# Two-pass graph layer: the own-feature products of block rows 4 to 7 are computed in block rows 0 to 2 and kept on the chip

### What does this kernel compute?

```
deg     = clip(sum(adj, axis=1) + 1, 1)
h_neigh = (adj @ X + X) / deg
z       = concat([X, h_neigh]) @ W + b
out     = relu(z) / max(norm(relu(z)), 1e-12)
x       = layernorm(X + out)
...
for k in range(2):
    x = tanh(concat([adj @ x, x]) @ W1[k])
x = layernorm(x_before + x)
```

### Which lines change?

For rows 7, 6, 5 and 4 the own products are computed ahead. `OWN_STEPS` says where: row 7's features are turned in row 0, step 5, and weighed with `w_self` in steps 6 and 7, four tiles each; row 6's follow in steps 8, 9 and 10 of row 0, row 5's in steps 8 to 10 of row 1, row 4's in steps 8 to 10 of row 2. ACT copies each of the three fills of `ps_epi` two steps after its first place: the turned features to `featT`, the products to `own_w`, which lies in the memory of `y_high`. In row 3, steps 4 to 7, DVE adds the bias to the upper own products (`bias_own`). The tiles of rows 4 to 7 are then weighed with three products, and `drain` adds the own products from `own_w`. Rows 0 to 3 are treated as before. The four transfers of `w_self` come first and have a semaphore of their own; the other 14 small transfers follow one place later.

```diff
-USES_1 = 1 + TB
-EPI_END = USES_1 * (NB - 1) + 1 + TB // 2
+OWN_STEPS = {7: (0, 5), 6: (0, 8), 5: (1, 8), 4: (2, 8)}
...
+        own_w = nc.alloc_sbuf_tensor_at("own_w", [P, 4, TB, P], F32, offset=y_high_at)
...
-                            for dst, src_ap in weights[3 * (k - 1):3 * k]:
-                                sp.dma_start(dst, src_ap).then_inc(weights_landed, 16)
+                                for dst, src_ap in weights[0:4]:
+                                    sp.dma_start(dst, src_ap).then_inc(own_weights_landed, 16)
+                            else:
+                                for dst, src_ap in weights[3 * k - 2:3 * k + 1]:
+                                    sp.dma_start(dst, src_ap).then_inc(weights_landed, 16)
...
+            def save_early(J, n):
+
+                act.wait_ge(epi_filled, USE["own", J, n])
+                into = featT[:, :] if n == 0 else own_w[:, J - 4, 4 * (n - 1):4 * n, :].rearrange("p t c -> p (t c)")
+                act.activation(into, ps_epi[:, :], ACT.Copy).then_inc(epi_drained, 1)
...
-                    if s == STEPS - 1:
+                    for row, (at, step) in OWN_STEPS.items():
+                        if at == J and 2 <= s - step < 5:
+                            save_early(row, s - step - 2)
+                    if s == STEPS - 1 and J not in OWN_STEPS:
                         save_own(J)
...
+            def weigh_early(J, half):
+
+                pe.wait_ge(own_weights_landed, OWN_WEIGHTS)
+                pe.wait_ge(epi_drained, USE["own", J, 1 + half] - 1)
+                for t in range(4):
+                    tile = 4 * half + t
+                    mm = pe.matmul(ps_epi[:, t * P:(t + 1) * P], featT[:, tile // 2 * P:(tile // 2 + 1) * P],
+                                   w_self[:, tile % 2], start=True, stop=True, skip_group_check=True)
+                mm.then_inc(epi_filled, 1)
...
                 pe.wait_ge(weights_landed, WEIGHTS)
+                pe.wait_ge(own_weights_landed, OWN_WEIGHTS)
...
-                weigh(ps_epi, t, 1, ONE, 3 * D)
+                weigh(ps_epi, t, 1, ONE[1:] if J in OWN_STEPS else ONE, 3 * D)
...
-                    if s == TURN_STEP:
+                    for row, (at, step) in OWN_STEPS.items():
+                        if at == J and s == step:
+                            turn(row)
+                        elif at == J and 0 < s - step < 3:
+                            weigh_early(row, s - step - 1)
+                    if s == TURN_STEP and J not in OWN_STEPS:
                         turn(J)
...
-                weigh(banks[pair % 2], 2 * pair, 2, ONE, 3 * D)
+                weigh(banks[pair % 2], 2 * pair, 2, ONE[1:], 3 * D)
...
+                if J in OWN_STEPS:
+                    own = own_w[:, J - 4]
+                    dve.wait_ge(own_biased, len(OWN_STEPS))
+                    for n in range(count):
+                        t = first + n
+                        dve.tensor_tensor(z[:, t * D:(t + 1) * D], ps[:, n, D:2 * D], own[:, t, D:2 * D],
+                                          ALU.add).then_inc(biased, 1)
+                    dve.tensor_copy(tiles(zpart[:, J, cols]), ps[:, :, 2 * D:3 * D])
+                    dve.wait_ge(biased, J * TB + first + count)
+                    for n in range(count):
+                        t = first + n
+                        ins = dve.scalar_tensor_tensor(z[:, t * D:(t + 1) * D], z[:, t * D:(t + 1) * D], rdeg[:, t:t + 1],
+                                                       own[:, t, 0:D], ALU.mult, ALU.add)
+                    ins.then_inc(epi_drained, 1)
+                    return
...
+            def bias_own(J):
+
+                dve.wait_ge(epi_drained, USE["own", J, 2])
+                top = own_w[:, J - 4, :, 0:D]
+                dve.tensor_tensor(top, top, bias[:, :].unsqueeze(1).to_broadcast([P, TB, D]), ALU.add).then_inc(own_biased, 1)
...
+                        if J == 3 and s in (4, 5, 6, 7):
+                            bias_own(11 - s)
```

More of the change, by code:

```diff
@@ L156, with bank_uses @@
 HIGH_PARTS = 0xFFFFF000
-USES_1 = 1 + TB
-EPI_END = USES_1 * (NB - 1) + 1 + TB // 2
 TURN_STEP = 12
+OWN_STEPS = {7: (0, 5), 6: (0, 8), 5: (1, 8), 4: (2, 8)}
+def bank_uses():
+    uses, count = {}, 0
+    for row in range(NB):
+        if row > 0:
+            for t in range(TB):
+                count += 1
+                uses["tile", row - 1, t] = count
+        for J, (at, step) in OWN_STEPS.items():
+            if at == row:
+                for n in range(3):
+                    count += 1
+                    uses["own", J, n] = count
+        if row not in OWN_STEPS:
+            count += 1
+            uses["turn", row] = count
+    return uses, count
+USE, EPI_ROWS = bank_uses()
+EPI_END = EPI_ROWS + TB // 2
 LN_EPS = 1e-5
@@ L197, in gnn_kernel @@
         row_bytes = TB * P * 4
+        y_high_at = place()
         y_high = sb("y_high", [P, 4, TB, P], F32R)
+        own_w = nc.alloc_sbuf_tensor_at("own_w", [P, 4, TB, P], F32, offset=y_high_at)
         y_mid = over("y_mid", feats_at[1] + 2 * row_bytes, [P, 2, TB, P])
@@ L287, in gnn_kernel @@
         weights_landed = sem("weights_landed")
+        own_weights_landed = sem("own_weights_landed")
+        own_biased = sem("own_biased")
         raw_landed = [sem(f"raw_landed{u}") for u in range(4)]
@@ L382, in gnn_kernel @@
         CONSTS = 3
-        WEIGHTS = 16 * 18
+        WEIGHTS = 16 * 14
+        OWN_WEIGHTS = 16 * 4
         GC = [22, 5, 12]
@@ L487, in save_acc @@
                         act.wait_ge(y_pair_ready, J - 4)
-                    act.wait_ge(epi_drained, USES_1 * J)
+                    act.wait_ge(epi_drained, USE["tile", J - 1, TB - 1])
                 for g in range(GROUPS):
@@ L493, in save_own @@
             def save_own(J):
-                act.wait_ge(epi_filled, USES_1 * J + 1)
+                act.wait_ge(epi_filled, USE["turn", J])
                 act.activation(featT[:, :], ps_epi[:, :], ACT.Copy).then_inc(epi_drained, 1)
+            def save_early(J, n):
+                act.wait_ge(epi_filled, USE["own", J, n])
+                into = featT[:, :] if n == 0 else own_w[:, J - 4, 4 * (n - 1):4 * n, :].rearrange("p t c -> p (t c)")
+                act.activation(into, ps_epi[:, :], ACT.Copy).then_inc(epi_drained, 1)
             for J in range(NB):
@@ L676, in turn @@
             def turn(J):
+                use = USE["own", J, 0] if J in OWN_STEPS else USE["turn", J]
                 pe.wait_ge(consts, CONSTS)
                 pe.wait_ge(xin_landed[J], 16)
-                if J > 0:
-                    pe.wait_ge(epi_drained, USES_1 * J)
+                if use > 1:
+                    pe.wait_ge(epi_drained, use - 1)
                 for pair in range(4):
@@ L710, in weigh_tile @@
                 pe.wait_ge(acc_saved, 2 * J + 1 + t // 4)
-                pe.wait_ge(epi_drained, USES_1 * J + 1 + t)
-                weigh(ps_epi, t, 1, ONE, 3 * D)
+                pe.wait_ge(epi_drained, USE["tile", J, t] - 1)
+                weigh(ps_epi, t, 1, ONE[1:] if J in OWN_STEPS else ONE, 3 * D)
             def block_one(J):
@@ L998, in finish_one @@
                 if n == 1:
-                    dve.wait_ge(epi_drained, USES_1 * (J + 1) if half is None else EPI_END - 2 + 2 * half)
+                    dve.wait_ge(epi_drained, USE["tile", J, TB - 1] if half is None else EPI_END - 2 + 2 * half)
                     dve.scalar_tensor_tensor(sqt, zt, 0.0, zt, ALU.max, ALU.mult).then_inc(signal, 1)
@@ L1058, in block_one @@
                     if J > 0 and 1 <= s <= TB:
-                        drain(J - 1, s - 1, 1, USES_1 * (J - 1) + 1 + s)
+                        drain(J - 1, s - 1, 1, USE["tile", J - 1, s - 1])
                     if n + 1 < ALL:
```

### Where does the old version spend its time?

One profiled execution on the slowest core, in us unless ns is written; L12 is line 12 of the kernel. 1 busy time (PEld: TensorE's weight loads), 2 busy tenths in 40 slices (PEclk: granted clock), 3 DMA queues, 4 the chain that ended last, 5 costly groups with the idle time before them and its releaser, 6 DMA issues.

```text
span 1267.3 us, 25605 instructions
## 1 busy us (share of the span) xinstructions
PE 1193.5 (94%) x9510; PEld 818.9 (65%) x9510; DVE 984.1 (78%) x2658; ACT 903.1 (71%) x1310; POOL 88.6 (7%) x80
## 2 busy tenths in 40 slices
PE   4889989989999999999999999899999999999996
PEld 2445646646556556656555656778888888887775
DVE  6888898798897897797798687775655555778895
ACT  6778888778778768668668764575645556887883
POOL 1000020020110110000020011000000000011111
PEclk9999999999999999999999999899999999999998
DMA  9999999999999999999899870000000000000000
GB/s 355 379 387 368 408 397 351 381 370 365 374 371 360 353 371 357 322 361 361 304 364 339 320 270 2 1 1 1 1 1 1 1 1 1 1 9 9 18 17 18
DMA packets 88045, 274.66 MB, mean 217 GB/s; under 512 B 22384, under 2 KB 22384, under 8 KB 87920
## 3 DMA queue, kind: packets, MB, share of 16 engines
q1 hardware_dynamic: 86880, 272.73, 57.9%
q10 hardware_dynamic: 1040, 0.26, 0.1%
HBM read 270.88 MB, written 2.10 MB: 215 GB/s over the span
## 4 chain that ended last, share of the span: by engine, by line
PE 74%; DVE 11%; DMA 5%; POOL 4%; issue 3%; ACT 1%; SPq 0%; DVEq 0%; POOLq 0%; ACTq 0%
PE acc L671 31%; PE acc L840 25%; PE ps_pack L662 7%; DMA raw<-in_adj 5%; PE ps_epi L700 4%; DVE marks L921 4%; PE ps_pack L802 2%; PE ps_pack L800 2%; POOL root L604 2%; DVE planes L939 2%; DVE packed L926 1%; POOL root L597 1%; PE ps_epi L780 1%; PE ps_epi L815 1%; DVE wide L1150 1%
## 5 line engine op out<-in xcount | busy, mean ns | idle before, releaser
L477 ACT ACTIVATE twos<-raw 128x1024 uint8<-128x1024 uint32 x512 | 536.0, 1051 | 144.2 <-DMA raw<-in_adj 144.2
L671 PE MATMUL acc<-planes,feats 128*128 128x512 fp8e4 x2512 | 567.9, 381 | 7.8 <-issue 7.8
L671 PEld LDWEIGHTS acc<-planes,feats 128*128 128x128 bf16 x2512 | 238.3, 98 | 278.7 <-issue 15.0
L921 DVE TENSOR_SCALAR marks<-raw 128x2048 uint8<-128x2048 f32 x256 | 308.2, 1219 | 22.4 <-DMA raw<-in_adj 22.1
L515 ACT ACTIVATE wide<-twos 128x2048 fp32r<-128x2048 fp8e4 x114 | 215.7, 1916 | 110.8 <-PE acc L840 100.8
L1150 DVE TENSOR_SCALAR wide<-twos 128x2048 fp32r<-128x2048 uint8 x114 | 139.4, 1223 | 74.2 <-PE acc L840 73.5
L662 PE MATMUL ps_pack<-pow,marks 128*128 128x64 bf16 x4096 | 141.8, 194 | 40.2 <-DVE marks L921 40.1
L662 PEld LDWEIGHTS ps_pack<-pow,marks 128*128 128x128 fp8e4 x4096 | 136.2, 98 | 62.6 <-issue 54.1
L939 DVE TENSOR_SCALAR planes<-packed 128x128 uint32<-128x128 uint32 x1024 | 150.8, 220 | 23.2 <-DVE packed L926 22.6
L840 PE MATMUL acc<-wide,x_high 128*128 128x512 f32 x512 | 127.0, 395 | 2.5 <-DVE wide L1150 2.2
L926 DVE TENSOR_SCALAR_CACHE_REDUCE packed<-ps_pack 128x512 uint8<-128x512 f32 x128 | 88.0, 688 | 37.1 <-PE ps_pack L662 36.7
(11 more groups left out here) (152 smaller groups left out, 933.9 us busy)
## 6 DMA issues: line engine op xcount, KB each, us to landing
raw<-in_adj SPq DMA_DIRECT2D x256, 1024.0 KB, 7.2
zpart<-in_x SPq DMA_DIRECT2D x7, 256.0 KB, 10.1
out<-result SPq DMA_DIRECT2D x7, 256.0 KB, 2.6
zpart<-in_x ACTq DMA_DIRECT2D x1, 256.0 KB, 9.1
out<-result SPq DMA_DIRECT2D x2, 128.0 KB, 2.5
w_own<-in_L_gnn_W SPq DMA_DIRECT2D x8, 16.0 KB, 8.5
w_a<-in_L_gnn_W SPq DMA_DIRECT2D x4, 16.0 KB, 8.2
w_y<-in_L_gnn_W SPq DMA_DIRECT2D x2, 16.0 KB, 8.3
```

What stands on the lines that cost most here:

```text
L477: ins = act.activation(signs[:, u % 2, q * BLK:(q + 1) * BLK], words.bitcast(U32), ACT.Sign, accum_out=nonzero[:, tile:tile + 1, I])
L671: mm = pe.matmul(acc[g][:, h, :], feats[g][:, I * TB + a, :], planes[:, h, a, :], start=(start or g in opens) and a == 0, stop=a == TB - 1 ...
L921: dve.tensor_scalar(out_ap.bitcast(U8), raw[:, u, :], 1.0, 64.0, ALU.is_equal, ALU.mult).then_inc(marked, 1)
```

### How long did it take before?

| what | us |
|---|---|
| three executions | 1266.0, 1266.76, 1269.11 |
| median | 1266.76 |
| the profiled execution, its own time | 1269.04 |
| span in the profile | 1267.3 |
| TensorE busy, of the span | 1193.5 |
| VectorE busy | 984.1 |
| ScalarE busy | 903.1 |

### What did the forecast say?

TensorE was taken to bound the kernel, above all in the tile steps of rows 5 to 7; 5.3 + 0.9 + 1.4 - 0 - 0.6 = 7.0 us less gave 1259.8 us, range 1257.0 to 1264.6.

### Did it help?

New time over old: 0.9937, so faster.

Compared on one chip, the kernel before took 1267.93 us (median of 4) and the changed one 1260.47 (median of 4): the ratio is 0.9937, with a 95% interval of 0.9922 to 0.9951, or 8.0 us less (6.2 to 9.9). That is faster by more than the 0.3% that a measurement can tell, and inside the range given. In two more comparisons, on two chips, the changed kernel came to 0.9936 (0.9921 to 0.9951) and 0.9934 (0.9918 to 0.9950). The profiled execution took 1260.95 us by its own time, with a span of 1259.2.

A forecast was written before the change was run, and what follows sets the result against it.

The forecast's parts named there:

- What bounds the kernel: TensorE bounds the tile steps of rows 5 to 7, busy all the time; transfers bound row 0.
- Tiles: Rows 5 to 7: 24 tiles each lose an own product of 0.22 us, 5.3 us saved, bounds 4.1 to 6.0.
- more than the 0.22 that goes, so TensorE stays the bound: Steps with 16 matmuls and a tile: DVE waits 0.39 us for the packing, so the 0.22 us saving shows.
- the row ends take it back: Rival: waits for marks ending rows 5 and 6 cancel their gains; 3.1 us stay, time 1263.7; chance 0.2.
- Turns: Step 12 of rows 6 and 7 each loses a 0.44 us turn, 0.9 us saved; rows 4 and 5 bring nothing.
- Seam: Four pairs at the seam lose eight products, 1.8 us, less 2 x 0.20 for longer drains: 1.4 us saved.
- Bias adds in row 3: DVE's four adds in row 3, 0.692 us each, cost 0.6 us in all, bounds 0 and 2.8.
- two times 0.30 us stay over: Steps 6 and 7 of row 3: DVE waits only 0.39 us, leaving 0.30 us of each bias add uncovered.
- Early work at nothing: Rows 0 to 2: added turns, own products (1.8 and 7.0 us) and ACT copies (6.9 us) cost 0, bounds 0 and 1.8.
- ACT's idle 1.46 us and TensorE's 1.00 and 1.18 are each wider than the piece put there: Argument that waits in rows 0 to 2 cover early work, against a rival of 8.7 us slower, chance 0.06.
- Further waits: TensorE's 64 added waits on a semaphore long at its value cost nothing; 0.8 us if each showed 0.03.
- Rule against row: Profile spacings, 0.110 us per own-product instruction and 0.44 per turn, kept over the skill's 81 ns per matmul and 275 per transpose.

The follow-up runs named there:

- A: Changed kernel with early work kept but unused: all tiles weighed with four products, every row turned in step 12; 0.9998 of the kernel before.
- C: Changed kernel with row 7's turn and own products in steps 10 to 12 of row 6 instead of row 0; 0.9966 of the kernel before.
- D: Changed kernel with DVE's copy of a row's own features at the end of its step 15, not in the next row's step 0; 0.9945 of before.
- H: Changed kernel plus row 3's own products early, own features copied earlier, row 7's second batch in row 4's step 12; 0.9925 and 0.9924 of before.
- G: Changed kernel with no early work in row 0: that of rows 7, 6, 5, 4 in rows 4, 3, 2, 1; 0.9954 of the kernel before.

### Why was the prediction right?

*What bounds the kernel* was right: where TensorE is busy all of a stretch, what is taken from it shows in full but for one step in each row, and where it waits for marks, what is put there costs nothing (A against C, the same 2.2 us).

*Tiles*, 5.3 us forecast. By TensorE's timeline the eight tile steps of rows 5, 6 and 7 are 1.59, 1.58 and 1.59 us shorter, 4.76 together: inside the bounds of 4.1 to 6.0, and 0.5 under the forecast. In 21 of the 24 steps the saving is 0.22 us; in step 1 of each row only 0.03, for DVE's marks are late there. The sentence "more than the 0.22 that goes, so TensorE stays the bound" was read from a step of row 3 and does not hold for the step behind the degrees and the copy (D); that lost 0.6. The savings went through to the row ends: the rows are 1.59 + 2.26 + 2.01 = 5.86 us shorter, of which 2 x 0.44 are turns. So the rival "the row ends take it back" falls, and with it the fear that transfers hold these rows. The 0.2 that is left is step 8 of row 6, 4.71 us before and 4.47 now, and it can't be put down to the tiles: in A, whose tiles keep all four products, the two multiplies around that step are 4.47 us apart as well. What lengthened it before stays open.

```profile
628.84 3.62 PE L709 MATMUL acc<-planes,feats 128*128 128x512 fp8e4 x16
...
633.31 3.62 PE L709 MATMUL acc<-planes,feats 128*128 128x512 fp8e4 x16
```

*Turns*, 0.9 forecast: step 12 of rows 6 and 7 fell from 6.55 to 6.11 us each, while row 4 kept its length and steps 12 and 13 of row 5 took 10.57 us together before and after, as argued from the earlier trace rows.

*Seam*, 1.4 forecast, 1.79 earlier and a drain 0.07 longer, so 1.7. The 2 x 0.20 that I took off for the drains' fifth operation was too much: only the last pair's drain stands behind TensorE, and its other operations became shorter (L1040 replaces a form that the earlier trace rows has at 281 ns):

```profile
L1040 DVE TENSOR_TENSOR z<-ps_epi,own_w 128x64 f32<-128x64 f32 x28 | 6.0, 221 | 20.9 <-PE ps_epi L751 20.9
```

*Bias adds in row 3*, 0.6 forecast, at most 0.05 found (91.04 against 91.00, and 91.00 in A). The step that failed is "two times 0.30 us stay over". Step 6 of row 3, PE's packing and DVE's first operation of the drain before:

```profile
333.48 1.10 PE L662 MATMUL ps_pack<-pow,marks 128*128 128x64 bf16 x32
...
333.68 0.28 DVE L981 SCALAR_TENSOR_TENSOR z<-ps_epi,rdeg,bias 128x64 f32<-128x64 f32 x1
```

and now:

```profile
332.65 0.68 DVE L1062 TENSOR_TENSOR own_w<-own_w,bias 128x512 f32<-128x512 f32 x1
...
333.69 1.10 PE L701 MATMUL ps_pack<-pow,marks 128*128 128x64 bf16 x32
...
334.39 0.28 DVE L1052 SCALAR_TENSOR_TENSOR z<-ps_epi,rdeg,bias 128x64 f32<-128x64 f32 x1
...
334.85 0.68 DVE L982 TENSOR_SCALAR_CACHE_REDUCE packed<-ps_pack 128x512 uint8<-128x512 f32 x1
```

The save begins 1.16 us behind the start of its packing, where it began 1.13 behind it (334.61 in the earlier trace rows): 0.03 us stays over, and steps 6 and 7 kept 5.28 us. The sum took durations, 0.692 and 0.39, on an engine whose operations overlap. By starts, drain and save were 0.93 us apart (333.68 to 334.61) and are 0.46 now, so the slack was 0.47.

*Early work at nothing* held (A), but not for the reason given. "ACT's idle 1.46 us and TensorE's 1.00 and 1.18 are each wider than the piece put there" fails for ACT in row 2, which stood 3.97 us before a copy; the counts behind it came late, one of the prediction's signs of being wrong. The refills of `raw` hung on DVE's marks there (25.6 of the 27.4 us that SP waited), and the row was no longer.

*Further waits.* TensorE got 60 of them in the weighing (56 tiles and 4 pairs), not 64; that changes nothing, as no gap shows before a tile in the chain of row 6.

*Sum.* 4.76 + 0.88 + 1.72 - 0.05 = 7.3 by the rows against 7.0 forecast; the three comparisons say 8.0 to 8.4, with 1.9 us of uncertainty each. That the sum came out so near is luck in part: the tiles were put 0.5 too high, the bias adds 0.55 too dear and the seam 0.3 too low, and these nearly cancel.

*Rule against row.* C weighs 8 own products in a stretch without waits in 2 x 0.89 us: 0.111 us for each of their 16 instructions. The Trainium skill, "TensorE: Matmul & The Clock Gate", section "Back-to-back issue gap", has about 81 ns for a matmul of 128 columns; this trace does not agree. C's turn took 0.44 us, 0.11 per transpose. The same page of the Trainium skill, section "Part 4: PE-mode transpose", has about 275 ns for a transpose in a kernel; the spacing here is less than half of it. The row decided rightly in both cases.

### What carries over to other kernels?

Work that is known early is worth moving only from steps where the engine never waits to steps where it waits for something else; read both from the same timeline and price the piece by its spacing in the chain. Cover is a matter of single steps: a batch of 0.89 us lengthened step 10 of row 4 by all of itself, and with the batch in step 12 the steps from 8 on took as long as without any early work. Before a saving is counted for every step, look for the steps in which another engine has extra work (here the degrees and a copy), for there it becomes that engine's wait; and on a kernel whose executions spread by 3 us, compare lengths of stages, in several profiles, and not only times. On an engine whose operations overlap, price by starts and not by durations.

### What did the runs show that I had not expected?

Row 0 differs between executions of one kernel: in H's two profiles row 1 began at 115.08 and at 116.62 us. In four of fourteen profiles a multiply of its step 12 ran at the lower clock, and these four are the ones in which row 1 began at 116.4 to 116.8 us instead of 115.1 to 116.0. What decides where such a multiply falls I can't say: these four have another one at 31 to 33 us, but so have two profiles without one in step 12.

The stretch behind the seam varies too. TensorE has had waits at the seam, and from 790 to 850 us its granted clock was 0.96 in the changed kernel's second profile and 0.89 in G's; rows of those two profiles:

```profile
790.00:850.00 60.00, 57.27 (x318) 48.96 (x317) 50.98 (x135) 43.84 (x36) 0.00 (x0) 0.96 0.00 1
```

```profile
790.00:850.00 60.00, 56.32 (x290) 47.89 (x291) 48.57 (x127) 41.13 (x35) 0.40 (x1) 0.89 0.00 1
```

The time from the end of row 7 to the end of the span was 1257.5 - 770.54 = 487.0 us in the first and 1262.5 - 772.31 = 490.2 in the second, with the same work. That is more than any term of the sum but one, so a single pair of times could have given a wrong size for most of them; the lengths of rows did not depend on it.
